# Cross attention of layers 1 and 3: the maximum over the keys taken in pairs, and the division by the sums of weights moved behind the output projection

## The edit

In `cross_attend` (x1 and x3) the maximum over the 12 chunks was taken by three reductions of 4 chunks each and two joins; it is now five elementwise maxima over two chunks at a time and one that folds the two halves. The sums of weights (row 96) are no longer inverted in each batch: ScalarE copies all 97 rows of the mix, unscaled, to `oT`; `wvo` gets a further row (which holds `bo` for head 0) and a further column with a 1 in that row, so the projection of each head gives its sum of weights as column 128. The projection of a tile of 2 batches goes in three rounds of 3, 3 and 2 heads, side by side in one bank; VectorE inverts their sums (112 x heads) and adds each head to `x`, scaled, by one `scalar_tensor_tensor`. ScalarE takes 4 instead of 3 exponentials ahead of the next copies. In `plain_cross` the new `wvo` is filled by GpSimd.

```diff
-    EARLY = 3
+    PAIRS = LC // 2
+    EARLY = 4
+    ROUNDS = ((0, 1, 2), (3, 4, 5), (6, 7))
...
-            def spread_inverse(n):
...
-            def project(t):
-                pe.wait_ge(s["normal_o"], TB * t + TB)
...
+            def project(t, k):
+                pe.wait_ge(s["o_kept"], TB * t + TB)
+
+                wait_from(pe, s["added"], H * t + ROUNDS[k][0])
+                for j, h in enumerate(ROUNDS[k]):
+                    last = nc.tensor.matmul(g.ps[0:P, 7, j * (D + 1):(j + 1) * (D + 1)],
+                                            oT[:, h, :, :].rearrange("p b t -> p (b t)"), wvo(h), start=True, stop=True,
+                                            skip_group_check=True)
                 last.then_inc(s["projected"], 1)
 
             def step(n):
+                due = n > 0 and n % TB == 0
                 for c in range(LC):
                     if more(n + 1):
                         scores(n + 1, c)
+                    if due and c in ROUND_AT:
+                        project(n // TB - 1, ROUND_AT[c])
                 for c in range(LC):
-                    if c == SPREAD_AT and n > 0:
...
-                        spread_inverse(n - 1)
+                    if c == LAST_ROUND_AT and due:
+                        project(n // TB - 1, len(ROUNDS) - 1)
                     mix(n, c)
...
-            def split_inverse(n):
...
-            def keep_spread(n):
...
+            def keep_mixed(n):
+                act.wait_ge(s["mixed"], n + 1)
+                if n >= TB:
+
+                    act.wait_ge(s["projected"], len(ROUNDS) * (n // TB))
+                nc.scalar.copy(oT[:, :, n % TB, :],
+                               g.ps[0:DC + 1, 3 + 2 * (n % 2), 0:R].rearrange("p (h t) -> p h t", h=H))\
+                    .then_inc(s["o_kept"], 1)
...
             for n in range(g.B):
+                if n > 0:
+                    keep_mixed(n - 1)
                 for c in range(LC):
                     if more(n + 1):
                         keep_scores(n + 1, c)
...
-            def part_max(n, j):
...
-            def join_max(n, j):
...
+            def pair_max(n, j):
+                if j == 0:
+                    dve.wait_ge(s["copied"], LC * n + 4)
+                    if n > 0:
+
+                        dve.wait_ge(s["top_turned"], n)
+                    one, two, out = sc[:, n % 2, 0:2, :], sc[:, n % 2, 2:4, :], top[:]
+                elif j < PAIRS - 1:
+                    dve.wait_ge(s["copied"], LC * n + 2 * j + 4)
+                    dve.wait_ge(s["paired"], PAIRS * n + j)
+                    one, two, out = top[:], sc[:, n % 2, 2 * j + 2:2 * j + 4, :], top[:]
+                else:
+                    dve.wait_ge(s["paired"], PAIRS * n + j)
+                    one, two, out = top[:, 0, :], top[:, 1, :], top[:, 0, :]
+                nc.vector.tensor_tensor(out, one, two, ALU.max).then_inc(s["paired"], 1)
...
-            def invert(n):
...
-            def normalize_mixed(n):
...
+            def weigh(t, k):
+                first, H_ = ROUNDS[k][0], len(ROUNDS[k])
+                bank = g.ps[0:P, 7, 0:H_ * (D + 1)].rearrange("p (h d) -> p h d", h=H_)
+                dve.wait_ge(s["projected"], len(ROUNDS) * t + k + 1)
+                nc.vector.reciprocal(shares[:, first:first + H_], bank[:, :, D]).then_inc(s["shares"], 1)
+                dve.wait_ge(s["shares"], len(ROUNDS) * t + k + 1)
+                for j, h in enumerate(ROUNDS[k]):
+                    if h:
+                        dve.wait_ge(s["added"], H * t + h)
+                    nc.vector.scalar_tensor_tensor(out=g.x[:, t, :], in0=bank[:, j, 0:D], scalar=shares[:, h:h + 1],
+                                                   in1=g.x[:, t, :], op0=ALU.mult, op1=ALU.add).then_inc(s["added"], 1)
+
+            def largest(n, t=None):
+                for j in range(PAIRS):
+                    if more(n):
+                        pair_max(n, j)
+                    if t is not None and j in (1, 3, 5):
+                        weigh(t, j // 2)
...
+                link = in_order(pool, s["cleared"])
+                link(nc.gpsimd.memset(wvo[:], 0.0))
+                link(nc.gpsimd.memset(wvo[DC:DC + 1, :, D:D + 1], 1.0))
+                link(nc.gpsimd.tensor_copy(wvo[DC:DC + 1, 0, 0:D], bo[DC:DC + 1, :]))
```

More of the change, by code:

```diff
@@ L1753, with cross_attend @@
 SLOTS = 4
-def cross_attend(nc, g, sb, name, H, wqk, wvo, out_row):
+def cross_attend(nc, g, sb, name, H, wqk, wvo):
     R = H * S
     G, RG = R // P, P
-    RING, PARTS, EXPS, CONTEXTS = 3, 3, 6, 3
-    CP, CE = LC // PARTS, LC // EXPS
-    EARLY = 3
+    RING, EXPS, CONTEXTS = 3, 6, 3
+    CE = LC // EXPS
+    PAIRS = LC // 2
+    EARLY = 4
+    ROUNDS = ((0, 1, 2), (3, 4, 5), (6, 7))
     HALF = H // 2
@@ L1771, in cross_attend @@
     sc = sb(f"{name}_sc", [LP, 2, LC, R])
-    top = sb(f"{name}_top", [LP, PARTS, R])
+    top = sb(f"{name}_top", [LP, 2, R])
     negmax, diag = sb(f"{name}_negmax", [RG, 2, G]), sb(f"{name}_diag", [RG, 2, G, RG], F32R)
-    inverse = sb(f"{name}_inverse", [DC + 1, R])
-    inverse_high, inverse_low = (sb(f"{name}_{n}", [DC + 1, R], F32R) for n in ("inverse_high", "inverse_low"))
     ones_r = sb(f"{name}_ones_r", [128, 128], F32R)
-    spread = sb(f"{name}_spread", [DC, R])
-    oT = sb(f"{name}_oT", [DC, H, TB, S])
-    SPREAD_AT, QUERIES_AT, TURN_AT, SHIFT_AT, PROJECT_AT = 2, 0, 3, 6, 8
+    shares = sb(f"{name}_shares", [P, H])
+    oT = sb(f"{name}_oT", [DC + 1, H, TB, S])
+    QUERIES_AT, LAST_ROUND_AT, TURN_AT, SHIFT_AT = 0, 1, 3, 6
+    ROUND_AT = {3: 0, 7: 1}
     more = lambda n: n < g.B
@@ L1784, in cross_attend @@
     with stage(nc, name, *[f"context_{u}" for u in range(CONTEXTS)], "keys_0", "keys_1", "set", "q", "q_high", "q_low",
-               "k_high", "k_low", "scores", "copied", "part_max", "joined", "top_turned", "negmax", "diag",
-               "minus_max", "shifted", "probs", "mixed", "inverse", "inverse_high", "inverse_low", "spread",
-               "spread_kept", "normal_o", "projected", "added") as (block, s):
+               "k_high", "k_low", "scores", "copied", "paired", "top_turned", "negmax", "diag",
+               "minus_max", "shifted", "probs", "mixed", "o_kept", "projected", "shares", "added") as (block, s):
         context = [s[f"context_{u}"] for u in range(CONTEXTS)]
@@ L1839, in turn_top @@
             def turn_top(n):
-                pe.wait_ge(s["joined"], (PARTS - 1) * (n + 1))
+                pe.wait_ge(s["paired"], PAIRS * (n + 1))
                 for r in range(G):
@@ L1857, in mix @@
                     if not (n < 2):
-                        pe.wait_ge(s["normal_o"], n - 1)
+                        pe.wait_ge(s["o_kept"], n - 1)
                 if c % CE == 0:
@@ L1889, in step @@
                         scores(n + 1, c)
+                    if due and c in ROUND_AT:
+                        project(n // TB - 1, ROUND_AT[c])
                 for c in range(LC):
-                    if c == SPREAD_AT and n > 0:
-                        if n % TB == 1 and n > 1:
-                            pe.wait_ge(s["added"], n // TB)
-                        spread_inverse(n - 1)
+                    if c == LAST_ROUND_AT and due:
+                        project(n // TB - 1, len(ROUNDS) - 1)
                     mix(n, c)
@@ L1902, in step @@
                         minus_max(n + 1)
-                    if c == PROJECT_AT and n > 0 and n % TB == 0:
-                        project(n // TB - 1)
             pe.wait_ge(s["set"], 1)
@@ L1915, in _ @@
                 step(n)
-            spread_inverse(g.B - 1)
-            project(g.T - 1)
+            for k in range(len(ROUNDS)):
+                project(g.T - 1, k)
         @block.gpsimd
@@ L1928, in diagonal @@
                 if not (n < 2):
-                    pool.wait_ge(s["inverse_low"], n - 1)
+                    pool.wait_ge(s["minus_max"], n - 1)
                 pool.wait_ge(s["negmax"], n + 1)
@@ L1952, in _ @@
             diagonal(0)
-            for n in range(g.B + 1):
-                if n > 0:
-                    split_inverse(n - 1)
+            for n in range(g.B):
                 if more(n + 1):
@@ L2012, in _ @@
                     high_queries(n + 3)
-                if n > 0:
-                    keep_spread(n - 1)
                 if more(n + 1):
@@ L2017, in _ @@
                         exponentials(n + 1, j)
-            keep_spread(g.B - 1)
+            keep_mixed(g.B - 1)
         @block.vector
@@ L2088, in _ @@
             for n in range(g.B):
[L2089 to L2094, removed]
+                largest(n + 1, n // TB - 1 if n > 0 and n % TB == 0 else None)
                 if more(n + 1):
@@ L2101, in _ @@
                         shift(n + 1, j)
[L2102 to L2106, removed]
+            for k in range(len(ROUNDS)):
+                weigh(g.T - 1, k)
 def plain_cross(layer):
@@ L2115, in sublayer @@
         wkT, wvT = (sb(f"{name}_{n}", [DH, H, DC]) for n in ("wkT", "wvT"))
```

(19 more changed lines are left out.)

## The computation

```python
# HEADS 8, DIM_HEAD 64; context: 1500 keys of 96 numbers for each batch
def _L1_xattn_ref(x, context, Wq, Wk, Wv, Wo, bo):      # _L3_xattn_ref computes the same
    q = (x @ Wq).reshape(B, Nq, HEADS, DIM_HEAD)
    k = (context @ Wk).reshape(B, context.shape[1], HEADS, DIM_HEAD)
    v = (context @ Wv).reshape(B, context.shape[1], HEADS, DIM_HEAD)
    sim = jnp.einsum('bihd,bjhd->bhij', q, k) * SCALE
    attn = jax.nn.softmax(sim, axis=-1)
    out = jnp.einsum('bhij,bjhd->bihd', attn, v)
    return out.reshape(B, Nq, HEADS * DIM_HEAD) @ Wo + bo
...
x = x + _L1_xattn_ref(_layernorm(x, axis=-1), ctx_768, ...)
...
x = x + _L3_xattn_ref(_layernorm(x, axis=-1), ctx_768, ...)
```

## Where the time went without the edit

| what | us |
| --- | --- |
| time, median of 3 (lowest, highest) | 2664.69 (2657.65, 2671.33) |
| the profiled execution: span of its slowest core (core 6) | 2642.5 |
| spans of the 8 cores | 2598.5 to 2642.5 |
| span of core 0, from which the groups of rows are taken | 2636.0 |
| first and last start of a maximum (L2029) on core 0 | 1142.6, 2532.3 |
| of one join of two maxima (L2037, 125x448) on VectorE | 0.625 |
| of one division by the spread sums (L2065, 96x448) on VectorE | 0.621 |
| of one maximum over the turned keys (L2041, 112x500) on VectorE | 0.679 |
| of one splitting of 96x448 queries (L2024) on VectorE | 0.609 |
| of one diagonal of the maxima (L1932) on GpSimd | 0.932 |
| of one copy of 96x1500 keys (L1973) on ScalarE | 1.447 |
| of the wait of VectorE for minus the maxima (L2049 for L1849), 27 times from 1200 to 1860 us | 59.7 |

### One profiled run, no edit

How to read it: one execution, slowest core, us unless ns; L and a number is a source line. 1 busy time by engine, 2 the same in 40 slices (tenths; PEclk the granted TensorE clock), 3 DMA queues, 4 the chain that set the end, 5 groups by cost and what they waited for, 6 DMA issues and landing times. The chain is left out here.

```text
span 2642.5 us, 29826 instructions; the slowest of 8 cores (2598.5 to 2642.5 us)
## 1 busy us (share of the span) xinstructions
PE 2087.8 (79%) x10586; PEld 1573.5 (60%) x10586; DVE 1704.3 (64%) x2289; ACT 994.6 (38%) x1756; POOL 821.5 (31%) x734
## 2 busy tenths in 40 slices
PE   5999919999889997768889889889857645425777
PEld 4888819898777776755555555555525624415534
DVE  3555538877536665658988989989851359643661
ACT  2333312222167762335545545545512213112431
POOL 2370037766377763212222222222210103101210
PEclk9999955656689998869999999999976866566786
DMA  1000025433010000011111111111110020001200
GB/s 48 1 1 1 1 69 161 122 112 106 9 41 25 9 5 1 15 53 53 47 42 53 47 41 53 48 41 53 36 49 20 7 70 18 0 10 20 69 2 11
DMA packets 51285, 103.86 MB, mean 39 GB/s; under 512 B 13426, under 2 KB 32142, under 8 KB 51136
## 3 DMA queue, kind: packets, MB, share of 16 engines
q1 hardware_dynamic: 39482, 95.57, 12.2%
q10 hardware_dynamic: 11658, 6.39, 1.0%
HBM read 101.81 MB, written 0.14 MB: 39 GB/s over the span
## 5 line engine op out<-in xcount | busy, mean ns | idle before, releaser
L1862 PE MATMUL ps<-x_sc,x_tok 125*97 125x448 f32 x864 | 398.8, 595 | 0.0
L2029 DVE TENSOR_REDUCE x_top<-x_sc 125x448 f32<-125x1792 f32 x108 | 353.7, 3300 | 18.6 <-ACT x_sc L1977 18.0
L1982 ACT ACTIVATE x_sc<-x_sc 125x896 f32<-125x896 f32 x216 | 205.6, 952 | 357.6 <-DVE x_sc L2049 353.9
L2049 DVE TENSOR_TENSOR x_sc<-x_sc,ps 125x896 f32<-125x896 f32 x216 | 218.7, 1081 | 85.3 <-PE ps L1849 85.3
L1862 PEld LDWEIGHTS ps<-x_sc,x_tok 125*97 125x97 f32 x864 | 150.3, 183 | 150.0 <-issue 144.7
L1977 ACT COPY x_sc<-ps 125x448 f32<-125x448 f32 x432 | 212.3, 535 | 61.7 <-PE ps L1836 51.1
L1834 PE MATMUL ps<-x_q_high,x_k_high 96*125 96x448 f32 x432 | 182.0, 421 | 8.6 <-DVE x_q_low L2024 2.5
L1359 POOL TENSOR_TENSOR f_h_low<-f_h,f_h_high 128x448 fp32r<-128x448 f32 x128 | 155.2, 1225 | 60.0 <-ACT f_h_high L1391 58.0
L1932 POOL TENSOR_TENSOR x_diag<-ident,x_negmax 112x448 fp32r<-112x448 f32 x36 | 33.6, 932 | 425.6 <-DVE x_negmax L2041 425.6
L209 POOL TENSOR_SCALAR stat<-stat 112x4 f32<-112x4 f32 (+1 forms) x42 | 8.0, 191 | 500.4 <-DVE stat L194 415.1
L1836 PE MATMUL ps<-x_q_high,x_k_low 96*125 96x448 f32 x432 | 163.3, 378 | 0.0
(11 more groups left out here) (499 smaller groups left out, 4757.1 us busy)
## 6 DMA issues: line engine op xcount, KB each, us to landing
x_kT<-in_ctxT SPq DMA_DIRECT2D x68, 562.5 KB, 8.7
x_tok<-in_ctx SPq DMA_DIRECT2D x36, 568.4 KB
x_raw<-in_ctx SPq DMA_DIRECT2D x32, 568.4 KB
f_w<-in_L_ffn_ew SPq DMA_DIRECT2D x12, 256.0 KB
f_raw<-in_L_ffn_WfcT SPq DMA_DIRECT2D x10, 256.0 KB
f_raw<-in_L_ffn_WprojT SPq DMA_DIRECT2D x10, 256.0 KB
x_top_tok<-in_ctx SPq DMA_DIRECT2D x4, 568.4 KB
x_top_kT<-in_ctxT SPq DMA_DIRECT2D x4, 562.5 KB
```

The lines of the kernel that those rows point to most:

```text
L1862: last = nc.tensor.matmul(g.ps[0:DC + 1, 3 + 2 * (n % 2), 0:R], tok[:, n % CONTEXTS, c, :], sc[:, n % 2, c, :], start=(c == 0), stop=(c == ...
L1982: nc.scalar.activation(part, part, ACT.Exp).then_inc(s["probs"], 1)
L2029: nc.vector.tensor_reduce(top[:, j, :], sc[:, n % 2, j * CP:(j + 1) * CP, :].rearrange("p c r -> p r c"), AX_X, ALU.max).then_inc(s["part_ ...
L2049: nc.vector.tensor_tensor(part, part, under(g.ps[0:LP, 4, 0:R], CE), ALU.add).then_inc(s["shifted"], 1)
```

## Measured

Faster: a run takes 6.3% less time than it did.

The kernel after the change takes 2487.5 and 2492.3 us, the kernel before 2661.2 us (median of 4, 2648.0 to 2671.3). The ratio is 0.9374, with a 95% interval from 0.9327 to 0.9421: faster by 6.3%. Two more runs of it, at 2622.9 and 2628.9 us, are left out, as the cores of one die had a lower clock in them. The profiled executions end at 2642.5 us before and 2490.5 us after, 152 us apart. The ratio stands for 14 us more. They lie in the spread of the kernel before: run again beside the experiments it took 2644.4 us (median of 7), 154 us above the kernel after.

A forecast was written before the change was run, and what follows sets the result against it. The prediction took VectorE as the limit before and a loop through ScalarE and TensorE after, 21.6 us a step; 87 us in x1's steps, 6 at its ends and 12 in x3 come off 2664.7: 2560 us, between 2520 and 2600.

The forecast's parts named there:

- VectorE is the limit before, and its sum falls to 15 us: In x1's steps: VectorE sets the pace before the change, and its work falls from about 22 to 15 us a step.
- A step of 21.6 us, for a loop through ScalarE and TensorE of 20.4 and 1.2 for the interrupted steps: In x1: copies, exponentials, mixes and maxima form a 20.4 us loop; projection rounds add 1.2; 24.4 us before becomes 21.6.
- Its own work: TensorE in a step of x1: 24.4 us less 3.8 of waiting and about 1 for the spreading, 19.5 us.
- The interruption by the projection: In every second step of x1: waits of 1.5 and 0.7 us for added heads, with the rounds' matmuls 2.4 us.
- About 6 us at the ends of x1 and 12 us in all of x3: Outside x1's 31 steps: x1 gains about 6 us at its ends, and x3, with 4 batches, about 12.
- the forecast 105: Whole kernel: 87 us from 31 steps of x1, about 6 at its ends and about 12 in x3, off 2664.7.

## Looking back

### Why the prediction was right in direction and saw 105 of 152 us

**The main cause** of the 6.3% is that the maximum over the keys takes VectorE 6.1 us a batch (five elementwise maxima of 1.09 us and one of 0.63) in place of 11.2 us (three reductions of 3.3 us and two joins of 0.63), in a stage that VectorE limited. With the maxima alone changed the kernel took 0.9448 of the time before, and x1 and x3 together fell by 156.0 us on a core, against 151.8 us for the whole change. The other part of the change, the division behind the projection (with a fourth early exponential), took 0.9918 by itself: it gains about 16 us at the end of each of the two stages and loses 7 us in the steps of x1. Added to the maxima it gains 26 us in the two tails and gives all of it back in the steps (20.50 us with the maxima alone, 21.41 with both), through the waits of the projection's rounds.

**What also came with the maxima: the clock.** Before the change TensorE stood 2.2 to 3.9 us for the maxima in each step, and its granted clock was the lower level for 92 of the 765 us of the steps. VectorE waited 1.25 us for minus the maximum where the clock was full and up to 3.65 us where it was not, 2.22 in the mean; with the maxima alone changed the clock fell in no step but the first and the wait was 1.25 us. So by these rows about 1 us of the 4.2 by which a step is shorter in that kernel is the clock's, which the prediction leaves out.

**VectorE is the limit before, and its sum falls to 15 us: right.** The prediction took 22 us of VectorE's work in a step, and 15 after the change. VectorE was busy 177.7 of 200 us before and 136.5 after, which is 14.6 us a step, and TensorE's wait for the maxima, 3.8 us a step, is gone. The Trainium skill, "VectorE: DVE Perf Modes", section "Rules for kernel authors", calls `tensor_reduce` the slowest operation of the engine and advises to restructure around it. The traces agree: a reduction takes 3.305 us for the 1792 scores of a partition, 1.84 ns for each, and an elementwise maximum that reads as many takes 1.09 us.

**A step of 21.6 us, for a loop through ScalarE and TensorE of 20.4 and 1.2 for the interrupted steps: nearly right, by errors that offset each other.** It measured 21.41. The undisturbed step is 19.3 us, not 20.4: the prediction let TensorE begin its mixes after all twelve copies and two late exponentials, 8.3 us, but TensorE needs only the ninth copy for its last scores, and begins to mix some 7 us after ScalarE's first copy. Its own work, 19.5 us in the prediction, is 18.4: with three early exponentials a step lasted that long and TensorE did not stand in it. The interruption by the projection costs 4.4 us in the mean in every second step, not 2.4. Of these the matmuls and additions are 0.9 us (a step with a projection took 20.2 us, and the kernel 0.9232 of the time before, when the rounds did not wait), where the prediction left 0.2; the waits at the full clock are 2.7, not 2.2; and 0.8 is the granted clock, a term that the prediction put at nothing. After the wait at the second round it fell to 1.2 GHz in eight of 14 such steps on core 0, and scores then came 1.12 us apart in place of about 0.6. Another term missed the other way: the step before is 24.66 us, not 24.4, as 660 us hold 26.8 steps and not 27. So 31 steps gained 100.9 us in place of 87.

**About 6 us at the ends of x1 and 12 us in all of x3: the step that failed.** The terms were mis-sized. The ends of x1 gave 21.8 us (5.1 in the head, 16.7 in the tail) and x3 gave 29.2 (4.6 in the head, 9.1 in its three steps, 15.6 in the tail). These 33 us and the 14 of the steps are the 47 that separate the forecast 105 from the 152 us of the traces. Taken off 2664.7 us, the 33 alone would have left the forecast inside its range and the 47 put it under 2520. Most of the way from there to 2490 us is the spread of the kernel before, which took 2664.7 us at one time and 2644.4 at another. The prediction gives no working for its 6 us. The head of x1 is the maxima's: with them alone changed it was 24.4 us, after the whole change 23.9. In the tail the chain behind the last mix shrank by 4.6 us, from 12.0 to 7.4. But 12 us more went between the last diagonal and the end of the last mix, 26.4 us before and 14.4 after. From the timeline of the kernel before, core 0:

```profile
1926.06 2.00 PE L1882 MATMUL ps<-x_wvo,x_oT 96*112 96x128 f32 x16
...
1935.41 0.65 PE L1873 MATMUL ps<-x_inverse_high,x_ones_r 1*96 1x448 f32 x1 [3.59 <-issue]
...
1936.37 10.18 PE L1862 MATMUL ps<-x_sc,x_tok 125*97 125x448 f32 x20
...
1946.59 2.96 DVE L2057 RECIPROCAL x_inverse<-ps 1x448 f32<-1x448 f32 x1 [8.93 <-PE ps L1862]
```

TensorE stands 3.6 us there for the inverse of the batch before, with no scores to make meanwhile, and spreads it; ahead of that it does a projection of 2.2 us; and its mixes then follow each other every 0.51 us (20 records in 10.18 us), against 0.38 after the change (34 in 12.94).

The timeline of the tail of x1 after the change, core 0, shows the mixes in one piece, and the rounds behind them:

```profile
1781.72 12.94 PE L1860 MATMUL ps<-x_sc,x_tok 125*97 125x448 f32 x34
...
1794.70 0.53 ACT L1961 COPY x_oT<-ps 97x448 f32<-97x448 f32 x1 [5.61 <-PE ps L1860]
1795.29 0.92 PE L1870 MATMUL ps<-x_wvo,x_oT 97*112 97x129 f32 x6 [0.62 <-ACT x_oT L1961]
...
1797.73 0.89 PE L1870 MATMUL ps<-x_wvo,x_oT 97*112 97x129 f32 x6 [1.52 <-DVE x L2038]
```

The granted clock goes with it. The windows of core 0 over the two tails of x1, of the kernel before:

```profile
1918.00:1959.00 41.00, 30.27 (x85) 15.84 (x85) 15.16 (x15) 6.75 (x8) 4.29 (x5) 0.75 0.00 0
```

and of the kernel after:

```profile
1779.00:1802.00 23.00, 18.44 (x61) 8.94 (x59) 10.01 (x18) 6.44 (x8) 0.93 (x1) 0.96 0.00 0
```

A clock of 0.75 against 0.96 says that the kernel before spent much of its tail at 1.2 GHz, the lower of the two levels; ahead of it TensorE had stood idle for 4.65 us at the maxima and then for 3.6. It was at 1.2 GHz until 1924.2 us again from 1934.5 to 1941.3, where it went back to full while TensorE mixed, and from 1951.5 on. The Trainium skill, "TensorE: Matmul & The Clock Gate", Part 1, says that the throttled state is the default and that activity releases it; the traces agree. An estimate of the 12 us from these rows: TensorE worked some 10 us at half its pace, which cost 5; the wait is 3.6, the projection 2.2 and the spreading 1. Most of the tail's gain belongs to the division: with the maxima alone changed the tail stayed at 35.8 us (the 2.7 less are the clock, which was full at its start), with the division and the fourth early exponential it fell to 22.7, and with three early exponentials after the change it was 22.0, so it isn't the exponential.

### What to carry to other kernels

A reduction over a few slabs of a tile is worth replacing by elementwise maxima over wide pairs of slabs where VectorE limits: it was 5.1 us of 24.7 a batch here, and by itself it gave as much as the whole change. A row of small dependent rounds, placed amid the matmuls that feed another engine, costs more than its waits: here 1 us of work, 2.7 us of waits at the full clock, and 1.0 or 2.5 us more in the steps in which TensorE's granted clock fell after the wait. Look at the clock behind each wait of TensorE, in the mean over a stage it hardly shows (0.96). Where a stage has a head and a tail of its own, size them from the trace and not as a remainder: here two tails, in which nothing hides a serial chain, held 32 of 152 us, and a stage of four batches gave 29 us.

### What the runs showed of the hardware

**VectorE and GpSimd slow each other.** With the maxima alone changed, the elementwise maximum of 896 columns took a mean of 1.30 us in place of 1.09. Of those on core 0 from 1200 to 1800 us the 72 that met no work of GpSimd took 1.09 us, the 29 that met only its subtraction of one partition and 448 columns took 1.49 to 1.84 us, though they overlapped for 0.88 us on average, and the 15 that met its cast and its subtraction took 1.26. The subtraction itself shows 1.86 us in place of 1.13. The timeline of that kernel, core 0:

```profile
1412.78 1.09 DVE L2042 TENSOR_TENSOR x_top<-x_sc 125x896 f32<-125x896 f32 x1
1412.87 1.42 POOL L1944 CAST x_inverse_high<-x_inverse 1x448 fp32r<-1x448 f32 x1 [6.55 <-issue]
1413.97 5.60 DVE L2042 TENSOR_TENSOR x_top<-x_top,x_sc 125x896 f32<-125x896 f32 x4
1414.37 1.86 POOL L1946 TENSOR_TENSOR x_inverse_low<-x_inverse,x_inverse_high 1x448 fp32r<-1x448 f32 x1
```

The Trainium skill, "VectorE: DVE Perf Modes", section "Two Vector instructions with no wait between them", says that VectorE reads its second SBUF input through an interface shared with GpSimd; these rows agree. In the kernel after, GpSimd has no such work beside the maxima, and all 108 of them in this stretch took 1.08 to 1.09 us.

**A reciprocal along a row is costly.** On one partition and 448 columns it took 2.96 us, 6.6 ns a column; on 112 partitions and 3 columns 0.17 us. Sums of weights that lie across the partitions are inverted far faster than along a row.

**Cores with the same program differ in a stage that the change doesn't touch.** The cross attention of layer 0 takes about 310 us on some cores and 345 to 350 on others, in both kernels: on core 0 345.1 us before and 310.0 after, on core 2 310.2 and 346.1. The window from 400 to 660 us has a granted clock of 0.59 or 0.62 and TensorE busy for 258 or 255 of 260 us where it is long, and 0.73 and 252 us where it is short. What decides it is not shown. Every profiled execution has some long cores, and these set its end, so that the comparison of the slowest cores holds while that of one core's span does not.
